# Mask and shift of attention scores on VectorE, norm scale and key carry on ScalarE

## The diff under test

The mask was cast to bf16 and brought into the scores' PSUM bank by a matmul with a bf16 identity, ahead of the score matmuls. Now it stays in fp32 and VectorE adds it to the scaled scores. The subtraction of the maxima goes from GpSimd to VectorE, the carry of the last 32 keys from VectorE to ScalarE, and the multiplication and addition of `lnc` (`ln_g`, `ln_b`) from VectorE to ScalarE.

```diff
@@ TensorE, scores @@
-                t = units[n][1]
-                pe.matmul(score_ps[j][:, :, :], ident_low[:, :], mask[:, t:t + 1, :].to_broadcast([P, HC, KEYS]),
-                          start=True, stop=False)
                 for i in range(PC):
...
-                                       start=False, stop=(i == PC - 1))
+                                       start=True, stop=True)
@@ ScalarE @@
+            def carry_k(n):
...
+                act.activation(kT[n % 2][:, :, :, 0:WINDOW], kT[1 - n % 2][:, :, :, P:P + WINDOW], ACT.Copy)\
+                   .then_inc(S["k_carried"], 1)
+            def scale_and_shift(n):
...
+                act.wait_ge(ffn_weights[layer % 2], loaded(layer, FFN_DMAS))
+                after(act, S["xhat_ready"], m)
+                act.activation(xn[:, :], xn[:, :], ACT.Identity, scale=lnc[layer % 2][:, 0:1],
+                               bias=lnc[layer % 2][:, 1:2]).then_inc(S["xn_ready"], 1)
                 copy_v(n + 1, 1)
+                carry_k(n + 1)
+                scale_and_shift(n - 1)
                 exp(n, 1)
@@ VectorE @@
-            def carry_k(n):
...
+            def mask_scores(n, j):
...
+                dve.tensor_tensor(sm[:, r, :], sm[:, r, :], mask[:, t:t + 1, :].to_broadcast([P, HC, KEYS]), ALU.add)\
+                   .then_inc(H["scores_masked"][j], 1)
+            def shift_scores(n, j):
...
+                dve.tensor_tensor(sm[:, r, :], sm[:, r, :], mx[:, r].unsqueeze(2).to_broadcast([P, HC, KEYS]),
+                                   ALU.subtract).then_inc(H["scores_shifted"][j], 1)
@@ VectorE, normalise @@
                 dve.tensor_tensor(xn[:, :], dev[:, :], rstd_ps, ALU.mult).then_inc(S["xhat_ready"], 1)
-                after(dve, S["xhat_ready"], m)
-                dve.tensor_scalar(xn[:, :], xn[:, :], lnc[layer % 2][:, 0:1], lnc[layer % 2][:, 1:2], ALU.mult, ALU.add)\
-                   .then_inc(S["xn_ready"], 1)
@@ VectorE, order of a step @@
                 add_squares(n, 0)
-                carry_k(n)
...
                 scale_scores(n, 0)
+                mask_scores(n, 0)
                 maxima(n, 0)
+                shift_scores(n, 0)
                 deviations(n - 1)
                 rotate(n + 1, 2)
                 rotate(n + 1, 0)
                 scale_scores(n, 1)
+                mask_scores(n, 1)
                 add_eps(n - 1)
                 maxima(n, 1)
+                shift_scores(n, 1)
                 modulate_rest(n)
                 add_squares(n + 1, 2)
                 add_squares(n + 1, 3)
                 normalise(n - 1)
@@ GpSimd, order of a step @@
-                shift_scores(n, 0)
...
-                shift_scores(n, 1)
```

More of the change, by code:

```diff
@@ L92, in __init__ @@
         self.base = sb("rot_base", [P, 4, FRAME_TILES, DH])
-        self.mask_in = sb("mask_in", [P, FRAME_TILES, KEYS])
-        self.mask = sb("mask", [P, FRAME_TILES, KEYS], BF16)
-        self.ident_low = sb("ident_low", [P, P], BF16)
+        self.mask = sb("mask", [P, FRAME_TILES, KEYS])
         self.edge = sb("edge", [P, 1])
@@ L124, in load_constants @@
     sp.dma_start(early.base[:, :, :, :], rot_tables).then_inc(early.consts_in, 16)
-    sp.dma_start(early.mask_in[:, :, :], masks).then_inc(early.consts_in, 16)
+    sp.dma_start(early.mask[:, :, :], masks).then_inc(early.consts_in, 16)
     sp.dma_start(early.edge[:, :], edge_flag).then_inc(early.consts_in, 16)
@@ L161, in load_feedforward_weights @@
                      allow_slow_non_contiguous=True).then_inc(done, 16)
-ATTN_DMAS, FFN_DMAS, CONST_DMAS, FILLS, TABLES = 4, 10, 3, 14, 6
+ATTN_DMAS, FFN_DMAS, CONST_DMAS, FILLS, TABLES = 4, 10, 3, 12, 6
 def loaded(layer, dmas):
@@ L184, in fill_buffers @@
     elif step == len(zeros) + 1:
-        pool.tensor_copy(early.ident_low[:, :], ident[:, :]).then_inc(filled, 1)
         pool.wait_ge(early.consts_in, CONST_DMAS * 16)
-        pool.tensor_copy(early.mask[:, :, :], early.mask_in[:, :, :]).then_inc(filled, 1)
     elif step == FILL_STEPS - 1:
@@ L215, in feedforward_stack @@
     wqkv, wo, w1, w2, b1c, lnc = early.wqkv, early.wo, early.w1, early.w2, early.b1c, early.lnc
-    rot, mask, ident_low, edge = early.rot, early.mask, early.ident_low, early.edge
+    rot, mask, edge = early.rot, early.mask, early.edge
     minus_half, mean_w, xs, kT, vw, xf, hid = (early.minus_half, early.mean_w, early.xs, early.kT, early.vw, early.xf,
@@ L313, in feedforward_stack @@
         H = {name: [sem(f"{name}{j}") for j in range(2)] for name in (
-            "scores_ready", "scores_scaled", "max_ready", "scores_shifted", "exp_ready", "probs_copied", "den_ready",
+            "scores_ready", "scores_scaled", "scores_masked", "max_ready", "scores_shifted", "exp_ready", "probs_copied", "den_ready",
             "rden_ready", "pv_ready", "o_scaled", "out_copied")}
@@ L697, in copy_k @@
                 last.then_inc(C["turn_copied"][c], 1)
+            def carry_k(n):
+                if not 0 <= n < N:
+                    return
+                if n - 2 in att:
+                    for used in H["scores_ready"]:
+                        after(act, used, att[n - 2])
+                for c in range(QC, QK):
+                    after(act, C["turn_copied"][c], n - 1)
+                act.activation(kT[n % 2][:, :, :, 0:WINDOW], kT[1 - n % 2][:, :, :, P:P + WINDOW], ACT.Copy)\
+                   .then_inc(S["k_carried"], 1)
             def exp(n, j):
@@ L742, in square_dev @@
                 act.activation(dev2[:, :], dev[:, :], ACT.Square).then_inc(S["dev_squared"], 1)
+            def scale_and_shift(n):
+                m = att.get(n)
+                if m is None:
+                    return
+                layer = units[n][0]
+                act.wait_ge(ffn_weights[layer % 2], loaded(layer, FFN_DMAS))
+                after(act, S["xhat_ready"], m)
+                act.activation(xn[:, :], xn[:, :], ACT.Identity, scale=lnc[layer % 2][:, 0:1],
+                               bias=lnc[layer % 2][:, 1:2]).then_inc(S["xn_ready"], 1)
             def gelu(n):
@@ L840, in scale_scores @@
                                   ALU.mult).then_inc(H["scores_scaled"][j], 1)
+            def mask_scores(n, j):
+                if n not in att:
+                    return
+                t = units[n][1]
+                r = slice(HC * j, HC * j + HC)
+                after(dve, H["scores_scaled"][j], att[n])
+                dve.tensor_tensor(sm[:, r, :], sm[:, r, :], mask[:, t:t + 1, :].to_broadcast([P, HC, KEYS]), ALU.add)\
+                   .then_inc(H["scores_masked"][j], 1)
             def maxima(n, j):
@@ L845, in maxima @@
                 r = slice(HC * j, HC * j + HC)
-                after(dve, H["scores_scaled"][j], att[n])
+                after(dve, H["scores_masked"][j], att[n])
                 dve.tensor_reduce(mx[:, r], sm[:, r, :], AX.X, ALU.max).then_inc(H["max_ready"][j], 1)
+            def shift_scores(n, j):
+                if n not in att:
+                    return
+                r = slice(HC * j, HC * j + HC)
+                after(dve, H["max_ready"][j], att[n])
+                dve.tensor_tensor(sm[:, r, :], sm[:, r, :], mx[:, r].unsqueeze(2).to_broadcast([P, HC, KEYS]),
+                                   ALU.subtract).then_inc(H["scores_shifted"][j], 1)
             def denominators(n, j):
@@ L896, in normalise @@
                     return
-                layer = units[n][0]
-                dve.wait_ge(ffn_weights[layer % 2], loaded(layer, FFN_DMAS))
                 after(dve, S["rstd_spread"], m)
@@ L1008, in normalise_k @@
                     .then_inc(k_normed[c - QC], 1)
[L1010 to L1016, removed]
             def inverse_std(n):
```

## The program it belongs to

```python
def ffn_stack(x):                       # 16 heads of 64, windows of 32
    for i in range(6):
        x = attn_layer(shift_tokens(x), ...) + x
        x = ffn_layer(shift_tokens(x), ...) + x

def local_attention(q, k, v):           # each window sees itself and the one before
    sim = jnp.einsum('bhwie,bhwje->bhwij', bq, bk2) * QK_SCALE
    sim = jnp.where(mask, -jnp.finfo(sim.dtype).max, sim)
    attn = jax.nn.softmax(sim, -1)
    ...

def ffn_layer(x, g, bln, W1, b1, W2, b2):
    mu = x.mean(-1, keepdims=True)
    var = ((x - mu) ** 2).mean(-1, keepdims=True)
    xn = (x - mu) / jnp.sqrt(var + 1e-05) * g + bln
    a, gate = jnp.split(xn @ W1 + b1, 2, -1)
    return a * jax.nn.gelu(gate, approximate=False) @ W2 + b2
```

## Where the time went without the edit

| | |
|---|---|
| time, median of 3 runs | 698.25 us (698.0 to 702.43) |
| profiled execution: its time, span of the slowest core | 696.29 us, 694.5 us |
| PE (TensorE) busy | 612.3 us, 88% |
| DVE (VectorE) busy | 496.6 us, 72% |
| ACT (ScalarE) busy | 446.4 us, 64% |
| POOL (GpSimd) busy | 406.5 us, 59% |
| 480 to 520 us: PE, DVE, ACT, POOL busy of 40 us | 38.44, 31.62, 31.05, 37.43 |
| granted TensorE clock in 480 to 520 us | 1.00 |

### One profiled run, no edit

How to read it: one execution, slowest core, us unless ns; L and a number is a source line. 1 busy time by engine, 2 the same in 40 slices (tenths; PEclk the granted TensorE clock), 3 DMA queues, 4 the chain that set the end, 5 groups by cost and what they waited for, 6 DMA issues and landing times. The chain is left out here.

```text
span 694.5 us, 15918 instructions; the slowest of 8 cores (687.9 to 694.5 us)
## 1 busy us (share of the span) xinstructions
PE 612.3 (88%) x5727; PEld 352.5 (51%) x5727; DVE 496.6 (72%) x962; ACT 446.4 (64%) x894; POOL 406.5 (59%) x437
## 2 busy tenths in 40 slices
PE   2827999999989987589988899999999999999984
PEld 1402333333332323256665567776676677767674
DVE  4547877777773765688766787788787787888862
ACT  3601676776654665347776667777787777787870
POOL 4700001222020032699895999998998988998850
PEclk9955999999995999899999999999999999999996
DMA  6643234334542230274333453464363454542210
GB/s 126 143 127 106 79 87 100 90 96 131 160 141 77 77 96 21 56 209 113 84 78 111 137 122 79 113 196 100 98 178 90 106 166 130 119 97 76 71 40 11
DMA packets 56613, 73.55 MB, mean 106 GB/s; under 512 B 11604, under 2 KB 37208, under 8 KB 55756
## 3 DMA queue, kind: packets, MB, share of 16 engines
q1 hardware_dynamic: 55184, 71.67, 39.5%
q10 hardware_dynamic: 840, 0.84, 0.5%
q0 software_dynamic: 512, 0.02, 0.0%
HBM read 54.80 MB, written 17.56 MB: 104 GB/s over the span
## 5 line engine op out<-in xcount | busy, mean ns | idle before, releaser
L1806 ACT ACTIVATE probs<-exp_ps 128x448 f32<-128x448 f32 x256 | 127.4, 543 | 96.9 <-PE exp_ps L1742 55.7
L1818 DVE TENSOR_REDUCE maxima<-max_ps 128x1 f32<-128x1024 f32 x112 | 134.3, 1215 | 62.6 <-PE max_ps L1710 36.4
L989 POOL TENSOR_TENSOR rn<-ss,minus_half 128x8 f32<-128x8 f32 x78 | 129.7, 1663 | 6.5
L1905 POOL DMA_DIRECT2D qst<-mrow x16 | 8.6, 539 | 183.3 <-DVE mrow L1839 183.3
L996 POOL TENSOR_TENSOR t<-t 128x512 f32<-128x512 f32 x78 | 99.1, 1273 | 27.9 <-DVE t L815 27.5
L1740 PE MATMUL exp_ps<-qst,kst 85*128 85x448 bf16 x256 | 80.6, 370 | 4.5 <-DMA qst<-mrow 3.5
L441 PE MATMUL proj_ps<-wqkv,xs 128*128 128x512 f32 x156 | 81.5, 606 | 2.5 <-DVE t L815 1.7
L812 DVE TENSOR_TENSOR t<-proj_ps,rot 128x512 f32<-128x512 f32 x78 | 53.7, 689 | 23.0 <-ACT sq L660 22.4
L1755 PE MATMUL acc_ps<-probs,vst 128*9 128x448 f32 x512 | 63.1, 566 | 5.0 <-ACT probs L1806 4.8
L1702 PE MATMUL max_ps<-kmx,qmx 32*128 32x512 bf16 (+1 forms) x256 | 47.8, 423 | 15.8 <-DMA band<-lines 12.2
L696 ACT ACTIVATE kT<-turn_ps 64x512 f32<-64x512 f32 x80 | 47.3, 591 | 17.4 <-PE turn_ps L458 16.1
(11 more groups left out here) (209 smaller groups left out, 1176.0 us busy)
## 6 DMA issues: line engine op xcount, KB each, us to landing
vw<-v_rows SPq DMA_DIRECT2D x38, 512.0 KB, 6.7
v_rows<-vals SPq DMA_DIRECT2D x40, 256.0 KB, 2.1
wqkv<-in_L_ffn_Wqkv SPq DMA_DIRECT2D x6, 1536.0 KB, 8.6
band<-lines SPq DMA_DIRECT2D x16, 288.0 KB
kst<-k_rows SPq DMA_DIRECT2D x16, 288.0 KB
ctx_rows<-y SPq DMA_DIRECT2D x14, 224.0 KB
wo_l<-in_L_ffn_Wo SPq DMA_DIRECT2D x6, 512.0 KB, 10.2
k_rows<-parts_k SPq DMA_DIRECT2D x8, 256.0 KB
```

The lines of the kernel that those rows point to most:

```text
L989: pool.tensor_tensor(rn[:, c, :], ss[:, c, :], minus_half[:, 0:HC], ALU.pow)\
L1806: act.activation(probs[step % PROBS][:, :], exp_ps[:, step % RING, 0:FRAME], ACT.Exp)\
L1818: dve.tensor_reduce(maxima[:, h % 2, qt, half:half + 1], max_ps[j % 2][:, :, :], AX.XY, ALU.max)\
```

## Forecast, written ahead of the run

TensorE's instruction stream was taken to bound the 19.39 us step; a second exponential delayed on ScalarE makes it about 20.7 us, 19 steps give +25 us, taken as +22: 720 us, range 708 to 728.

## On the chip

New time over old: 1.0534, so slower.

The kernel after the change takes 737.85 us (median of 4 runs, 734.67 to 739.98) where the kernel before takes 698.57 us (median of 4, the first three of them those given above). The ratio is 1.0534 with an interval from 1.0477 to 1.0592: slower by 39 us, or 5.3%. In the profiled executions the stack is where the time went. From the first inverse deviation of GpSimd to the last (19 of them, one in each step with queries) the kernel before took 322.78 to 682.41 = 359.6 us, the kernel after 327.83 to 725.87 = 398.0 us, 38.4 us more.

A forecast was written before the change was run, and what follows sets the result against it.

The forecast's parts named there:

- TensorE runs without gaps and its order bounds the step, so a late exponential lengthens it: Feedforward layers: TensorE's instruction stream bounds the 19.39 us step; the second exponential starts near 517.6 instead of 516.24.
- The mask matmuls are gained back nowhere: TensorE in the feedforward layers: two mask matmuls of 0.38 us a step go, but nothing behind the late transposes is shortened.
- The second half's passes make the norm's multiplication 0.9 us later, at 0.69 us each: VectorE: second-half mask and shift, partly absorbed, put the norm's multiplication at about 516.9, 0.9 us later.
- The scale and shift takes 0.31 us, like the square of `dev`: ScalarE: the norm's scale and shift, about 0.31 us, stands ahead of the second exponential.
- The step becomes 20.7 us, in sum +25 us, taken down to +22 for slack at layer edges: Feedforward layers: step about 20.7 us, 19 such steps give +25 us; +22 taken as some layer edges have slack.
- The clock was left out: TensorE in the feedforward layers: the prediction named no clock term and priced only the later chain.
- The rival that VectorE's load itself bounds the step: Rival B of the follow-up experiments, feedforward layers: VectorE's added passes as such bound the step; no chance given.

## Looking back

### Why the prediction was wrong in size and right in direction

The prediction was that the kernel becomes slower, since the second exponential would queue on ScalarE behind the norm's scale and shift, whose input VectorE makes later; it gave 720 us in a range from 708 to 728, and the kernel took 737.85 us.

The main cause of the slowdown of 39 us is this queue together with its late input. With the two operations of ScalarE in the other order and all else as after the change, the ratio to the kernel before falls from 1.0534 to 1.0211: about 23 us are gone, though every engine does the same work. With the mask back on TensorE, so that the input is no longer late, and the queue as after the change, the kernel took 707.69 and 710.2 us, about 29 us less. The same queue put into the kernel before, where the input isn't late, cost only 4.5 us (ratio 1.0065). In the trace of the kernel after, the scores of the second half are shifted at 517.18 us, the exponential starts at 519.06, and TensorE waits 1.73 us (32.5 us in all, 1.1 us before the change). The Trainium skill, in "PSUM — Partial Sum Buffer", section "Engine vs sequencer instructions", calls ScalarE's queue a strict FIFO. The trace agrees: the exponential, ready at 517.18, started only behind the scale and shift that began at 518.66.

Point by point:

- *TensorE runs without gaps and its order bounds the step, so a late exponential lengthens it.* Right. The transposes began 10.66 us after the first scores' bank was begun (506.25 to 516.91) and now begin 12.53 us after it (507.20 to 519.73), and the step, from one second exponential to the next, went from 19.39 to 21.34 us.
- *The mask matmuls are gained back nowhere.* Right: TensorE waits in the same step longer than the 0.76 us that they took.
- *The second half's passes make the norm's multiplication 0.9 us later, at 0.69 us each.* This step failed in size. It forecast 10.65 us from the scores' start to the multiplication; it was 11.09 us (507.20 to 518.29). The second mask pass took 1.30 us, as it met GpSimd's additions. When these were moved behind it, it took 0.69 us, and the shift that then met them took 1.79 us. In the stack of the kernel before no VectorE pass over 128x512 has two operands in SBUF, so its rows didn't show this. The Trainium skill, "SBUF — State Buffer", section "Who interferes with whom", says that a VectorE instruction with two SBUF inputs contends with a GpSimd instruction that reads SBUF, and calls the port pair that they share an exclusive lock. The shift that began 0.03 us behind the start of an addition, which takes 1.27 us, and took 1.79 us instead of 0.69 agrees.
- *The scale and shift takes 0.31 us, like the square of `dev`.* Too low: 0.49 us. The square has no operands of its own for scale and bias. The kernel before has a nearer row: in its first attention ScalarE does the same operation over 128x128, with a scale and a bias per partition (L1296), in 0.48 us. From the multiplication's start to the exponential's it is 0.77 us where 0.7 us had been put. The Trainium skill, "ScalarE: Activation LUTs", section "What ACT_TABLE_LOAD costs", puts 93 ns on each of the two as a per-partition operand, on top of 186 ns and 0.833 ns an element; an estimate from it is 479 ns for 128 elements, and the trace agrees with 493.
- *The step becomes 20.7 us, in sum +25 us, taken down to +22 for slack at layer edges.* Too short: ordinary steps are 21.2 to 21.4 us. The slack at the edges was there. With matmuls put into the wait, so that no clock was lost, the steps at an edge grew from 20.4 to 21.7 or 21.8 us, the others by more. In that kernel the stack took 389.2 us, 29.5 us more than the 359.6 of the kernel before, so the longer steps cost about 7.5 us more than forecast.
- *The clock was left out.* This term was put at nothing, without a reason, and it took the time well out of the range. The prediction had the wait of TensorE but priced only its length. In 8 of the 10 stretches of 40 us from 320 to 720 us the mean granted clock was 0.96. In seven of these the fall to 1.2 GHz stands at the end of a wait for the second exponential: all five waits of 2.24 us, at layer edges, were followed by it, and two of the ten of 1.73 us. The eighth came in the last step, at a wait of 1.33 us for the first exponential. The steps so hit mostly took 22.9 to 23.3 us. One of them shows the price: from the transposes to the next scores 10.27 us at the low clock (541.07 to 551.34), 8.81 us without (519.73 to 528.54). With useless matmuls put into the wait, which shrank to 0.86 us (1.36 at layer edges), the clock in the stack stayed at 1.00 up to its last steps and the kernel took 728.22 us, 7 to 10 us less than after the change.

Together: 22 us forecast, about 7.5 from the longer steps and 7 to 10 from the clock give 37 to 40 us, where 39 us were measured. Without the clock's part the kernel would have taken 728 to 731 us, at the upper end of the range; with it, it lies well outside. The rival that VectorE's load itself bounds the step falls: with ScalarE's order swapped VectorE was busy for 35.26 of 40 us, more than the 32.79 of the kernel after, and the kernel was faster. The same holds with the scale and shift back on VectorE (1.025). The other parts of the change aren't innocent: with the order swapped 2.1% remain, and with the mask back on TensorE a little over 1%. The carry of the keys on ScalarE ends at 517.49 us, 0.3 us behind the shift. It wasn't tried alone, but with the order swapped the exponential directly behind it started 0.21 us after the shift's end and TensorE's transposes waited 0.07 us, so it is no large part.

### What to carry to other kernels

Where engines take their work in a fixed order, ask of every moved operation what stands behind it in the new queue and whether its input is later than theirs: here an operation of 0.49 us with a late input, on an engine that was 64% busy, cost over half of 39 us, and swapping two lines got it back. Price a new wait of a full TensorE twice, by its length and by the clock behind it, and look whether it can be filled. When work moves to VectorE, look at what GpSimd does beside it, if both read their operands from SBUF.

### What the runs showed of the hardware that was not expected

- TensorE had one long wait in nearly every step of 21 to 23 us, and few and short ones beside it. The five waits of 2.24 us were all followed by about 3.4 us at 1.2 GHz, of the ten of 1.73 us two were, with 1.5 us lost where it was read off. The same kernel with the waits filled down to 0.86 us, and to 1.36 us at layer edges, stayed at 2.4 GHz from 320 up to 680 us. More work made it faster.
- A VectorE pass over 128x512 with both operands in SBUF took 0.69 us alone and up to 1.79 us beside a GpSimd addition of 128x512. The rotations, which read one operand from PSUM, took 0.68 us beside the same additions, and the first mask pass took 0.69 us beside GpSimd's power operation on 128x8.
- ScalarE's operation over 128x128 took 0.31 us without and 0.49 us with a scale and a bias of one value per partition.
